# Weight preparation moved into the steps of the first attention, which is rebuilt with four heads by half the keys

**Trace summary.** One profiled execution on the slowest core, in us unless ns is written; L12 is line 12 of the kernel. 1 busy time (PEld: TensorE's weight loads), 2 busy tenths in 40 slices (PEclk: granted clock), 3 DMA queues, 4 the chain that ended last, 5 costly groups with the idle time before them and its releaser, 6 DMA issues. The chain is left out here.

```text
span 858.0 us, 16830 instructions
## 1 busy us (share of the span) xinstructions
PE 691.9 (81%) x4627; PEld 414.0 (48%) x4627; DVE 723.5 (84%) x1826; ACT 649.3 (76%) x2172; POOL 466.6 (54%) x637
## 2 busy tenths in 40 slices
PE   0185888888557656899999999999999999965776
PEld 0152333333223324566666666666666666633333
DVE  7767689996589826999999999999999999956996
ACT  0656778785279717999999999999999999953551
POOL 1500011112246638877787788877888788602543
PEclk9996799999879969999999999999999999998997
DMA  8402445544114514788876878779877878860245
GB/s 286 158 1 72 137 148 154 156 139 134 45 35 93 105 22 93 137 142 148 135 142 125 149 146 143 134 132 148 146 138 129 152 140 139 141 103 12 60 96 129
DMA packets 322000, 103.91 MB, mean 121 GB/s; under 512 B 286933, under 2 KB 321143, under 8 KB 321655
## 3 DMA queue, kind: packets, MB, share of 16 engines
q1 hardware_dynamic: 321910, 102.89, 58.5%
HBM read 22.10 MB, written 6.29 MB: 33 GB/s over the span
## 5 line engine op out<-in xcount | busy, mean ns | idle before, releaser
L1299 ACT ACTIVATE psum<-psum,arena 128x256 f32<-128x256 f32 x256 | 136.0, 532 | 21.1 <-DVE arena L1415 20.8
L1371 DVE SCALAR_TENSOR_TENSOR arena<-psum,arena 128x256 f16<-128x256 f32 x256 | 110.8, 473 | 0.5 <-ACT arena L1316 0.5
L1316 ACT ACTIVATE arena<-psum,arena 128x256 f16<-128x256 f32 x256 | 100.3, 474 | 4.7 <-DVE arena L1384 1.2
L1461 PE MATMUL psum<-wq_t,arena 128*128 128x512 f16 x384 | 95.0, 384 | 9.6 <-DMA arena<-arena 6.7
L1493 PE MATMUL psum<-arena 128*128 128x512 f16 x384 | 94.4, 382 | 5.9 <-DVE arena L1398 4.3
L1253 POOL TENSOR_TENSOR arena<-arena 128x512 f32<-128x512 f32 x64 | 81.3, 1271 | 31.2 <-DVE arena L1390 31.1
L1483 PE MATMUL psum<-arena 128*128 128x256 f16 x768 | 95.7, 275 | 3.0 <-DMA arena<-arena 2.9
L1505 PE MATMUL psum<-wo_t,arena 128*128 128x256 f16 x768 | 94.5, 273 | 0.1
L1505 PEld LDWEIGHTS psum<-wo_t,arena 128*128 128x128 f16 x768 | 75.2, 98 | 22.9 <-issue 0.6
L1390 DVE TENSOR_TENSOR arena<-psum,arena 128x1024 f32<-128x1024 f32 x64 | 78.4, 1225 | 6.7 <-PE psum L1461 6.7
L1483 PEld LDWEIGHTS psum<-arena 128*128 128x128 f16 x768 | 75.1, 99 | 13.9 <-DMA arena<-arena 4.8
(11 more groups left out here) (189 smaller groups left out, 1663.6 us busy)
## 6 DMA issues: line engine op xcount, KB each, us to landing
arena<-split_scratch SPq DMA_DIRECT2D x96, 64.0 KB, 2.7
arena<-arena SPq DMA_TRANSPOSE x272, 3.4
arena<-in_x SPq DMA_DIRECT2D x32, 128.0 KB, 2.2
split_scratch<-arena SPq DMA_DIRECT2D x32, 128.0 KB, 1.8
arena<-in_L_ffn_w SPq DMA_DIRECT2D x2, 1024.0 KB, 7.1
x_rows<-in_L_xattn_Wq SPq DMA_DIRECT2D x1, 2048.0 KB, 13.5
ctx_t<-in_L_xattn_Wo SPq DMA_DIRECT2D x1, 2048.0 KB, 11.7
arena<-in_ctx SPq DMA_DIRECT2D x16, 128.0 KB, 2.2
```

Source lines behind the costliest of these rows:

```text
L1299: last = eng.activation(s_banks(u)[:, h, :], s_banks(u)[:, h, :], ACT.Exp, bias=bias[:, u % 2, h:h + 1], scale=r_q(u)[:, h:h + 1], accum_o ...
L1316: hi = eng.activation(p_hl[:, u % 2, 0, h, :], s_banks(u)[:, h, :], ACT.Copy, scale=share[:, u % 2, h:h + 1])
L1371: last = eng.scalar_tensor_tensor(p_hl[:, u % 2, 1, h, :], s_banks(u)[:, h, :], share[:, u % 2, h:h + 1], p_hl[:, u % 2, 0, h, :], ALU.mul ...
L1461: mm = eng.matmul(Q_BANK, y_t[:, b % 2, x, k, :], c.wq_t[:, w, k, SHARE * P * g:SHARE * P * g + SHARE * P], start=(n == 0), stop=(n == 5))
```

**Timings so far.**

- time, median of 3 executions: 859.18 us (856.25 to 859.39)
- span of the profiled execution: 858.0 us
- PE busy: 691.9 us (81%)
- DVE busy: 723.5 us (84%)
- ACT busy: 649.3 us (76%)
- POOL busy: 466.6 us (54%)

**Reference program.**

```python
def _L0_xattn_ref(q, k, v):          # B=16, D=128 (rows), T=256 (columns), 8 heads of 16 rows
    qn = _l2norm(q.reshape(B, 8, 16, Tq), axis=-2)
    kn = _l2norm(k.reshape(B, 8, 16, Tk), axis=-2)
    sm = jax.nn.softmax(5.0 * jnp.einsum('bhdq,bhdk->bhqk', qn, kn), axis=-1)
    return jnp.einsum('bhqk,bhdk->bhdq', sm, vh).reshape(B, Dv, Tq)

def weight_quant(w):                  # in both feed-forward stages
    scale = 1.0 / jnp.clip(jnp.mean(jnp.abs(w)), EPS)
    return jnp.clip(jnp.round(w * scale), -1, 1) / scale

x = x + _L0_xattn_ref(_layernorm(x), ctx_2048, ctx_2048)
x = x + _L0_ffn_ref(_layernorm(x), L0_ffn_w1, L0_ffn_w2)
x = x + _L1_xattn_ref(_layernorm(x), ctx_2048, Wq, Wk, Wv, Wo, q_norm_w, k_norm_w, pos, itok)
x = x + _L1_ffn_ref(_layernorm(x), L1_ffn_w1, L1_ffn_w2, L1_ffn_w3)
```

**Patch.**

`prepare` and `part_a` become one part, `opening`, of 86 steps. A unit is now four heads by half of the keys. The scores of a unit use two stacks, on rows 0 to 47 and 64 to 111, and its values go to four groups of 32 columns. A denominator is no longer inverted for every row: the results are copied from PSUM, transposed, 16 denominators of a row are inverted at once, transposed back and spread over the rows by a matmul with a 0/1 matrix, and multiplied in. High and low halves are made by GpSimd; the inverse lengths are kept in PSUM; `x` stays in `x_rows`, and GpSimd adds to it there. The context's halves are transposed by DMA. The weights go through two small buffers: every 8 steps one of the five ternary weights, from step 51 on every 2 steps one of ten parts of the others; they are scaled, clipped and split by the same kinds of operations as before, and transposed by DMA instead of TensorE. The tables of the second attention are computed in pieces at steps 0 to 39, their sines after the last step. `part_c` reads the weights in a new layout; the other parts are unchanged. The removed code stands above; of the new code the core is shown (without first-batch cases' helpers, and without the ternary weights' own functions, which are scheduled by `ternary_at`).

```diff
+def opening(core, x_in, ctx_in, ternary, attention, tables):
...
+    ROWS, RSTD, SQUARE, TURN, CLIP, LOG, ROOT, UNIT, HIGH, LOW = 0, 1, 1, 2, 2, 3, 4, 5, 5, 6
+    CTX_HIGH, CTX_LOW, CTX_TURN, LOAD = 3, 4, 5, 6
+    STORE, GATHER, SCORE, VALUES, KEEP, DENOM, RECIP, FLIP, SPREAD, RATIO, ADD = 7, 9, 12, 13, 17, 17, 18, 18, 19, 20, 20
+    STEPS = UNITS + ADD + 2
...
+    stack = c.local("stack_a", [P, 2, N_HEADS // 2, 2, D], F16)
...
+    score_banks = lambda v: c.psum[:, 2 * (v % 2):2 * (v % 2) + 2, :]
+    VALUE_BANK, SHARE_BANK, LEN_BANK, VT_BANK = (c.bank(n) for n in range(4, 8))
...
+    def keys_of(v):
+        return v % PAIRS // 2, v % 2
+    TERNARY, PART, ANGLES = 11, 51, 42
+    POSITIONS = [0, 3, 5, 7, 9] + [TERNARY + 8 * n + at for n in range(4) for at in (2, 4)]
...
+        def turn_part(n):
+            j = len(M) + n
+            eng.wait_ge(W["part_low"], n + 1)
+            eng.dma_start_transpose(PARTS[n][1].rearrange("p (t n) -> p t n", n=P), split[:, j % 2, :])\
+               .then_inc(w_turned[j % 2], 16)
...
+        def low(n):
+            eng.wait_ge(W["part_high"], n + 1)
+            high, low = split_halves(n)[:, 0, :], split_halves(n)[:, 1, :]
+            to, of, less = as_split(n, low), as_turned(n, part_raw(n)), as_split(n, high)
+            for k in range(2):
+                cut = slice(512 * k, 512 * k + 512) if PARTS[n][2] == "wo" else k
+                last = eng.scalar_tensor_tensor(to[:, cut], of[:, cut], W_SCALE, less[:, cut], ALU.mult, ALU.subtract)
+            last.then_inc(W["part_low"], 1)
...
+        def step(s):
+            m = ternary_at(s, 0)
+            if m:
+                add_up(m)
+            m = ternary_at(s, 6)
+            if m:
+                clip(m)
+            n = part_at(s, 2)
+            if n is not None:
+                low(n)
...
+            b = batch(s, GATHER)
+            if b is not None:
+                p = b % 2
+                eng.wait_ge(stored[p], 48 * (b // 2 + 1))
+                wait(eng, S["scores"], PAIRS * (b - 1))
+                for side in range(2):
+                    source = split_dram[p, 64 * side:64 * side + 64, :, :, :]\
+                        .rearrange("(h d) t w n -> (d t) h (w n)", h=N_HEADS // 2)
+                    eng.dma_start(stack[64 * side:64 * side + 3 * HD, p, :, :, :].rearrange("r h w n -> r h (w n)"), source)\
+                       .then_inc(stacked[p], 16)
+            b = batch(s, STORE)
+            if b is not None:
+                p = b % 2
+                eng.wait_ge(S["low"], b + 1)
+                wait(eng, stacked[p], 32 * (b // 2))
+                parts = halves[:, p, :, :, :].rearrange("p w s n -> p (w s) n")
+                for t, pair in enumerate((parts[:, 0::2, :], parts[:, 0::3, :], parts[:, 1:3, :])):
+                    eng.dma_start(split_dram[p, :, t, :, :], pair).then_inc(stored[p], 16)
+            b = batch(s, CTX_TURN)
+            if b is not None:
+                eng.wait_ge(S["ctx_low"], b + 1)
+                eng.dma_start_transpose(c.ctx_t[:, b, :, :].rearrange("p s (k r) -> p (s k) r", r=P),
+                                        ctx_hl[:, b % 2, :, :].rearrange("p s n -> p (s n)"))\
+                   .then_inc(ctx_turned[b % 2], 16)
...
+            b = batch(s, HIGH)
+            if b is not None:
+                eng.wait_ge(S["unit"], b + 1)
+                wait(eng, stored[b % 2], 48 * (b // 2))
+                eng.tensor_copy(halves[:, b % 2, :, 0, :], unit_pair).then_inc(S["high"], 1)
+            b = batch(s, LOW)
+            if b is not None:
+                eng.wait_ge(S["high"], b + 1)
+                eng.tensor_tensor(halves[:, b % 2, :, 1, :], unit_pair, halves[:, b % 2, :, 0, :], ALU.subtract)\
+                   .then_inc(S["low"], 1)
+            b = batch(s, CTX_HIGH)
+            if b is not None:
+                eng.wait_ge(ctx_loaded[b % 4], 16 * (b // 4 + 1))
+                wait(eng, ctx_turned[b % 2], 16 * (b // 2))
+                eng.tensor_copy(ctx_hl[:, b % 2, 0, :], yc[:, b % 4, 0, :]).then_inc(S["ctx_high"], 1)
+            b = batch(s, CTX_LOW)
+            if b is not None:
+                eng.wait_ge(S["ctx_high"], b + 1)
+                eng.tensor_tensor(ctx_hl[:, b % 2, 1, :], yc[:, b % 4, 0, :], ctx_hl[:, b % 2, 0, :], ALU.subtract)\
+                   .then_inc(S["ctx_low"], 1)
+            for n in range(2):
+                b = batch(s, ADD + n)
+                if b is not None:
+                    eng.wait_ge(S["ratio"], b + 1)
+                    wait(eng, S["added"], 2 * b + n)
+                    eng.tensor_tensor(c.x_rows[:, b, :], c.x_rows[:, b, :], ratio[:, n, :], ALU.add)\
+                       .then_inc(S["added"], 1)
+            weights(s)
...
+            keep_sums(s)
+            v = unit(s, SCORE)
+            if v is not None:
+                eng.wait_ge(S["scores"], v + 1)
+                wait(eng, S["values"], v - 1)
+                eng.activation(probs[:, v % 2, :, :].rearrange("p h n -> p (h n)"),
+                               score_banks(v).rearrange("p a n -> p (a n)"), ACT.Exp, scale=5.0)\
+                   .then_inc(S["exps"], 1)
+            b = batch(s, ROOT)
+            if b is not None:
+                eng.wait_ge(S["log"], b + 1)
+                eng.activation(LEN_BANK, length[:, :], ACT.Exp, scale=-0.5).then_inc(S["root"], 1)
+            b = batch(s, SQUARE)
+            if b is not None:
+                eng.wait_ge(S["y"], b + 1)
+                eng.wait_ge(ctx_loaded[b % 4], 16 * (b // 4 + 1))
+                wait(eng, S["lengths"], b)
+                eng.activation(sq[:, :], yc[:, b % 4, :, :].rearrange("p a n -> p (a n)"), ACT.Square)\
+                   .then_inc(S["sq"], 1)
+            b = batch(s, LOG)
+            if b is not None:
+                eng.wait_ge(S["clipped"], b + 1)
+                eng.activation(length[:, :], length[:, :], ACT.Ln, scale=LIFT).then_inc(S["log"], 1)
...
+            weights(s)
+        eng.wait_ge(T["abs"], 1)
+        eng.activation(angle, angle, ACT.Sin)
+        eng.activation(turns, turns, ACT.Sin, scale=-1.0, bias=half_pi[:, :])
...
+        for s in range(STEPS):
+            means(s)
+            b = batch(s, KEEP)
+            if b is not None:
+                eng.wait_ge(S["values"], PAIRS * (b + 1))
+                wait(eng, S["ratio"], b)
+                eng.tensor_copy(kept[:, :], VALUE_BANK).then_inc(S["kept"], 1)
+            b = batch(s, UNIT)
+            if b is not None:
+                eng.wait_ge(S["root"], b + 1)
+                wait(eng, S["low"], b)
+                eng.scalar_tensor_tensor(unit_rows[:, :], yc[:, b % 4, :, :].rearrange("p a n -> p (a n)"), LIFT**0.5,
+                                         LEN_BANK, ALU.mult, ALU.mult).then_inc(S["unit"], 1)
+            b = batch(s, RECIP)
+            if b is not None:
+                eng.wait_ge(S["turned"], b + 1)
+                columns = SHARE_BANK[:, HD:HD + 480].rearrange("p (e r) -> p e r", e=2)[:, :, 0:225:32]
+                wait(eng, S["shares_t"], b)
+                eng.reciprocal(shares[:, :].rearrange("p (e r) -> p e r", e=2), columns).then_inc(S["shares"], 1)
+            b = batch(s, ROWS)
+            if b is not None:
+                eng.wait_ge(S["rstd"], b // 4 + 1)
+                if b >= 4:
+                    eng.wait_ge(S["unit"], b - 3)
+                eng.tensor_scalar(yc[:, b % 4, 1, :], c.x_rows[:, b, :], mv[:, b, 0:1], rstd[:, b:b + 1],
+                                  ALU.subtract, ALU.mult).then_inc(S["y"], 1)
+                if b + 4 < BATCHES:
+                    average(b + 4)
+            b = batch(s, TURN)
+            if b is not None:
+                eng.wait_ge(S["vt"], b + 1)
+                wait(eng, S["values"], PAIRS * (b - 3))
+                if b == 0:
+                    eng.wait_ge(S["fills"], 3)
+                to = v_t[:, b % 4, :, :].rearrange("p (h s) d -> p h (s d)", s=2)\
+                                        .rearrange("p h (t d) -> p h t d", d=HD)[:, :, 0::3, :]
+                eng.tensor_copy(to, VT_BANK[:, 0:D].rearrange("p (h s d) -> p h s d", s=2, d=HD))\
+                   .then_inc(S["v_kept"], 1)
+            b = batch(s, CLIP)
+            if b is not None:
+                eng.wait_ge(S["lengths"], b + 1)
+                wait(eng, S["root"], b)
+                eng.tensor_scalar(length[:, :], LEN_BANK, TINY, None, ALU.max).then_inc(S["clipped"], 1)
+            b = batch(s, FLIP)
+            if b is not None:
+                eng.wait_ge(S["shares_t"], b + 1)
+                wait(eng, S["spread"], b)
+                eng.tensor_copy(share_t[:, :], SHARE_BANK[0:2 * N_HEADS, 0:P]).then_inc(S["share_rows"], 1)
+            b = batch(s, RATIO)
+            if b is not None:
+                eng.wait_ge(S["spread"], b + 1)
+                wait(eng, S["added"], 2 * b)
```

(157 more changed lines are left out.)

840 lines of the change are left out of this document (338 added, 502 removed).

**Effect.** New time over old: 0.961, so faster.

Each kernel is compared with the kernel before on the same chip. The changed kernel took 826.35 us (median of 4 executions, 818.87 to 828.35), the kernel before 857.71 us beside it; the ratio is 0.961, 95% interval 0.956 to 0.966. It is faster by 31 us; forecast were 76 us.

What follows compares the result with a forecast made beforehand. TensorE and VectorE bound the old steady part; afterwards three engines were close (ScalarE about 124 us, VectorE 120, TensorE about 116). At 80% use, about 153 us instead of 232.5 saves 79, less 3 for the clock: 783 us, range 766 to 808.

Steps and rivals of the forecast that it cites:

- The rebuilt attention: Attention batches in the opening: TensorE 6.9 us per batch instead of 7.5, VectorE 4.9 instead of 7.7.
- TensorE's sum at full clock: Work until the feed-forward stage, attention plus weights: TensorE about 116 us, beside VectorE 120 us and ScalarE about 124.
- 80% use of the busiest engine: Opening: three close engines in mutually waiting steps reach 80% use, about 153 us until feed-forward instead of 232.5, saving 79 us.
- The clock: TensorE's clock in the changed kernel: it rises later, for which 3 us of the saving were taken back.
- The strongest way to the other side: Opening: each of 86 steps waits for semaphores and scatter transfers, 2.7 us or more; stage 235 us; slower 0.02.
- The stages behind: Stages after the opening: they should keep their times, as their matmuls only read the weights in another layout.

**Why the prediction was wrong.**

**The main cause of the measured outcome.** The separate 70 us of weight preparation are gone, and that is the gain; over half of them came back as slower steps. With all weight work moved behind it, the rebuilt attention is finished at 154.1 us after the start, 8.4 us less than the 162.5 us that the old one took behind its 70 us; in the changed kernel the opening lasts 199.2 us. The 45.1 us between are: 1.9 us later first exponential, 11.8 us in the first 39 of the 64 units (a unit is four heads by half of the keys, with one exponential; 86.06 instead of 74.24 us), 29.4 us in the last 24 (69.1 instead of 39.7 us), and 2.0 us more from the last exponential to the end of the opening. The largest term comes from the loads and DMA transposes of the ten unquantised weight parts: without this traffic the last 24 units take 49.3 us. The 9.6 us that these have above 39.7 us stand beside the splitting on ScalarE and VectorE, which goes on there. It acts for the most part through TensorE's clock. The opening of the changed kernel and its last 24 units, then the same two stretches with the weight work behind the attention, and the last 24 units without the traffic of the parts:

```profile
core 0: us, PE busy (x) PEld busy (x) DVE busy (x) ACT busy (x) POOL busy (x), PEclk, DMA share, GB/s
0.00:199.20 199.20, 150.35 (x1080) 64.24 (x1080) 115.10 (x221) 118.33 (x149) 93.16 (x126) 0.81 0.84 181
118.78:187.89 69.11, 56.79 (x385) 22.84 (x385) 32.64 (x57) 39.26 (x47) 20.70 (x28) 0.64 1.02 208
```

```profile
0.00:154.10 154.10, 118.96 (x1043) 53.15 (x1043) 89.09 (x179) 93.68 (x122) 75.97 (x115) 0.96 0.61 137
105.06:144.76 39.70, 36.75 (x379) 16.86 (x379) 19.23 (x37) 29.52 (x35) 17.77 (x27) 1.00 0.53 114
```

```profile
122.60:171.91 49.31, 42.57 (x385) 18.72 (x386) 33.10 (x57) 38.78 (x47) 24.94 (x28) 0.90 0.47 100
```

For nearly the same matmuls (385 and 379) TensorE is busy 20.0 us longer in the last 24 units of the changed kernel than with the weight work away, and idle 9.4 us longer (12.3 instead of 3.0 us). So about two thirds of the 29.4 us are matmuls at the lower clock, and one third is waiting; some 1 us of the 20.0 is the weights' own sums. The next part starts 33.3 us earlier than before (232.5 to 199.2 us), and the time fell by 31 us.

**The rebuilt attention: right, with one size off.** The prediction estimated 6.9 us of TensorE's work for a batch instead of 7.5 us, and saw three engines close together. With the weights' work away, a batch takes 7.2 us in the steady part (1.80 us per unit, full clock, TensorE 18.52 of 20 us busy, which is 6.7 us per batch) against 8.5 us before. The three are not close there: ScalarE is busy for 15.04 of the 20 us and VectorE for 8.27. Four column groups instead of two brought a unit's value matmuls from 1.06 us to 0.64 us, both at full clock; the two timelines, of the kernel before and of the one after:

```profile
219.61 1.06 PE L515 MATMUL psum<-arena 128*32 128x256 f32 x8
```

```profile
81.81 0.64 PE L1131 MATMUL psum<-arena 128*32 128x256 f32 x8
```

The Trainium skill, TensorE: Matmul & The Clock Gate, Why this matters for your kernels, has outputs of small width put on separate column groups so that the matmuls run at the same time; the trace agrees, with a factor of 1.66 for twice the groups. The new transposes and spreads span 2.1 us of a batch at full clock (0.66, 0.27 and 1.15 us), where 1.7 us were estimated.

**The step that failed: TensorE's sum at full clock, and 80% use of the busiest engine with nothing for the transfers.** The prediction added the weights' work to the attention's sums by engine and got VectorE 120 us, ScalarE 124 us and TensorE 116 us. It took the fullest, ScalarE, at 80% (which is 155 us; it wrote 153), and took back 3 us for the clock. The sums of VectorE and ScalarE were right: in the opening of the changed kernel they are busy for 115.1 and 118.3 us. (With the weight work moved away, but not the tables, 89.1 and 93.7 us remain. So the weights alone are 26.0 and 24.6 us, where 42 and 29 were predicted.) TensorE is busy for 150.4 us instead of 116, at a mean granted clock of 0.81, and that makes it the fullest engine, at 75% use. About 7 us of it are the weights' own sums (5.1 and 2.1 us):

```profile
L1158 PE MATMUL psum<-t_d,ones_h 128*128 128x256 f16 (+3 forms) x14 | 2.8, 300 | 0.0
L1158 PE MATMUL psum<-t_b,ones_h 128*128 128x256 f16 (+1 forms) x12 | 2.3, 310 | 0.0
L1146 PE MATMUL psum<-arena,ones 128*128 128x1 f32 x10 | 2.1, 278 | 1.0 <-DVE arena L717 1.0
```

The rest of what it has above the 119.0 us with the weight work away, some 24 us, is matmuls at 1.2 GHz; this is the term that was put at 3 us. TensorE's idle time in the opening grew by 13.7 us beside it (35.14 to 48.85 us). The 153 us were also too few at full clock: the attention needs 154.1 us without any weights, as filling it takes 30.8 us to the first exponential and draining it 9.3 us after the last one started.

In the first 39 units, beside the ternary weights, TensorE is busy 9.5 of the 11.8 us longer, 6.2 us of them in the weights' own sums, and idle only 2.3 us longer. The weights' work is not spread evenly there. Every eight steps a whole ternary weight falls into a few of them: a 1.6 to 2.3 us reduction on VectorE stands in program order ahead of the small operations that TensorE waits for. Of the first ten batches four take 9.0 to 11.0 us and four 7.2 to 7.7 us. The timeline of the changed kernel shows one such place:

```profile
83.11 1.75 DVE L717 TENSOR_REDUCE arena<-arena 128x1 f32<-128x1536 f32 x1
...
86.50 0.69 DVE L1008 COPY arena<-psum 128x512 f32<-128x512 f32 x1
...
87.25 0.66 PE L1093 MATMUL psum<-ident,arena 128*128 128x128 f32 x4 [1.25 <-DVE arena L1008]
```

VectorE is busy for 5.89 of the 6 us from 83 to 89 us, and TensorE, which has to transpose what L1008 copies, waits 1.25 us. Over the 20 us around it VectorE is only 79% busy. No run took these reductions away alone, and by the 2.3 us of added idle time they are a small part.

The larger omission is that the sum had no term for the DMA engines and the queue that issues transfers. The changed kernel transposes the ten unquantised parts by DMA, where the kernel before used an idle TensorE. The queue of the changed kernel:

```profile
147.72 4.23 SPq L672 DMA_TRANSPOSE wq_t<-arena  x1
152.00 0.58 SPq L664 DMA_DIRECT2D arena<-in_L_xattn_Wo  x1
152.68 1.48 SPq L839 DMA_DIRECT2D split_scratch<-arena  x3
154.20 3.67 SPq L672 DMA_TRANSPOSE wkv_t<-arena  x1
```

Issuing one part's transpose holds the queue for 3.1 to 4.4 us in the first six, while the DMA engines are full (share 1.14 between 120 and 140 us), and the attention's store and gather stand in the same queue. Two parts, their loads, one store, one gather and one context transpose fill it from 147.7 to 160.7 us, 13 us for what should be one batch of 7.2 us.

Replacing the transposes by plain copies shortened the opening of the profiled execution by 13.6 us and the kernel's median by 8.3 us, leaving the loads out by 10.1 and 10.6 us, leaving out both by 19.3 and 18.0 us. With the traffic kept and the splitting on ScalarE and VectorE taken away the opening was only 6.8 us shorter, and TensorE then waited for its gather, up to 5.0 us at a time. In the changed kernel ScalarE waits 20.7 us for transposes that have not landed; with more buffers this turned into the same wait of TensorE, and the kernel's median fell by 9.8 us. The three single reliefs (815.73 to 818.09 us) are too close to be ranked. None brings the last units below 2.48 us each, where they take 1.65 us alone and 2.05 us without both loads and transposes, so it is the traffic as a whole, and not one wait, that holds them. Whether the full DMA engines or the shared issuing queue does more of it stays open: no run issued the attention's gather from another queue, and none transposed the parts on TensorE.

The Trainium skill, DMA: Bandwidth & Descriptors, Latency and other measured facts, gives 261 GB/s for a DMA transpose with a non-contiguous middle dimension, measured on one kernel. Here a part of 524,288 bytes took 3.1 us when nothing was beside it (four in 12.44 us), which is 169 GB/s, and about 4.3 us beside the loads; the measurement decides.

**The clock: the right fear, far too small.** In the changed kernel TensorE is at 1.2 GHz from 147.9 us until past the start of the feed-forward part, and before that from 130.8 to 141.1 us. It fell after waits: in the 4.8 us before 130.8 us TensorE was busy for 3.46 us, and in the 3.9 us before 147.9 us for 1.92 us. The value matmuls of a unit then take 1.08 us instead of 0.64 us. With plain copies in place of the transposes the last six units took 2.25 us each at half clock, where the traffic was nearly over, against 1.50 us each at full clock in the kernel with the weight work behind the attention. Without the parts' traffic the granted clock of the last 24 units is 0.90 instead of 0.64, and without any weight work it is 1.00; so the traffic brings the clock down. That its waits are what does it fits these rows, but no run set the waits apart from the rest.

**The strongest way to the other side** was 2.7 us or more for every step, with the kernel at 862 us. Steps of that length did occur, but only in the last 24 units (2.88 us each), and more by the clock than by waiting; the first 39 took 2.21 us.

**The stages behind** nearly kept their times, as said: 627.4 us against 625.5 us.

**What to carry to other kernels.**

When work is moved into the steps of a loop, add it up by resource and by stretch, with the DMA engines and the issuing queue as resources of their own: the idle time of the compute engines said nothing of a queue that needed 13 us for a batch of 7.2 us. Split TensorE's busy time into its own work and what the clock adds: waits of 9.4 us in the last 24 units stood beside 20.0 us of longer matmuls. And compare removals by the medians of whole kernels, not by one execution each: one profiled execution gave the plain copies 13.6 us, the medians 8.3 us.

**What the runs showed of the hardware.**

Issuing a DMA transpose of 512 KB took 3.5 to 4.8 us of the issuing queue where one followed another with loads beside it (DMA share 1.06 between 203 and 220 us), and 1.95 us for the first ternary weight, of the same size, in the kernel with the weight work behind the attention, where the share around it was 0.38; in these runs a long issue went with full engines. With plain copies TensorE was at 1.2 GHz from 148.9 to 176.2 us and busy for 25.39 of these 27.30 us; in the attention without weight work it was busy for 18.52 of 20 us between 120 and 140 us at 2.4 GHz.
